# A graph network on one core: bounded scatters and gathers, their waits, and the order of the first pass's rounds

## The chip, the cores and the metric

One Trainium2 chip, one of its cores. The metric is the device time of one execution in microseconds (us). The engines are TensorE (PE; its weight loads are PEld), VectorE (DVE), ScalarE (ACT), GpSimd (POOL) and SyncE (SP).

## What is computed

The reference takes 12,500 nodes of 32 features and 200,000 edges (sorted by their target) through four layers, each followed by a residual and a layer norm:

```
x = _layernorm(x + _L0_gnn_ref(x, edge_index, edge_weight1, edge_attr_3, edge_attr_5, L0_gnn_W))
x = _layernorm(x + _L1_gnn_ref(src, dst, x, ...))     # two Chebyshev blocks, then GAT attention
x = _layernorm(x + _L2_gnn_ref(x, src, dst, edge_attr_3, edge_attr_10, edge_weight, W1, W2))
x = _layernorm(x + _L3_gnn_ref(x, edge_index))        # sum over edges of x[src]
```

Each layer takes `x[src]` (and some `x[dst]`), computes a message for each edge, and sums the messages by target. The plain sums of rows (four in layer L1, `unnL`, and one in L3) are done as matmuls with the adjacency matrix. In L0, in the attention and in L2 each edge has a message of its own; there the rows of the sources are gathered.

## The kernel before, in words

Edges lie in [128 partitions, T = 1568 columns]; one column is 128 edges. Nodes lie in [128, NJ = 98, 32]. A chunk is 56 columns, so there are 28 chunks.

**The adjacency matrix** is 8 bits a cell, in DRAM (`adj`), zeroed in L0. Each edge writes its cell, by 1568 scatters of one byte a row (`scatter_cells`, line 800, no bound). An edge whose cell is written by a later one goes to a spare region behind the cells. The scatters of the chunks 0 to 5 and 20 to 27 (`PACED`) are held: each waits until the one two before it has landed. Those of the chunks 6 to 19 are not. The 1568 scatters come in this order: 336 (`HEAD`) at the end of L0's block, right behind its gathers; 24 behind the 98 row fetches of the norm stage; 760 at the start of the first dense pass (`cheb0a`), up to `PAUSE` = 1120; then the 56 gathers of `extra_i`; then the last 448.

**A dense pass** (`dense_pass`, line 593) multiplies the matrix with the table. It runs 11 rounds of up to 12 chunks of cells; a round is 7 slices, each loaded by SP into a ring of four buffers and used by 84 matmuls a node group (line 657). Rounds 0 to 2 hold the blocks of edges of nodes with many edges (`over`), the rest holds cells by node. In the first pass a round can only be loaded when enough chunks of scatters have landed (semaphore `scattered`). The order is `AS_READY`: 0, 3, 4, 5, 6, 7, 1, 8, 9, 2, 10. Rounds 2 and 10 need all 28 chunks; what rounds 3 to 9 need is worked out on the chip. When round 2 (`OV_R`) has been evicted, ACT turns `over` through DRAM, DVE adds it to the gathered `sums` and scans (lines 751 to 755), POOL scatters 56 columns of the result to `ov_rows` (line 700), ACT loads them back, and PE and DVE finish the pass block by block (lines 640 and 734, then 1373 to 1400).

**L2's pass** (`l2_pass`) works on one chunk at a time. POOL gathers the 56 columns of `z_l` for a chunk ahead of its use, two buffers in turn. Each pair of gathers (`PAIR = 2`) has one of two semaphores, and the first of a pair waits for the landing of the pair two before it: at most four are in flight. ACT takes a chunk's rows (`take`, lines 2229 and 2230) when all 56 have landed, and everything of the chunk on PE and DVE stands behind that. DVE works in pairs of products (lines 2394 and 2397), with an addition of products after every second pair (line 2404) and other work between.

Of the kernel before, what the change touches and what calls it, by code (L numbers as in the profile page):

```python
# [21 lines left out]
I32 = mybir.dt.int32  # L22
U8 = mybir.dt.uint8
F8 = mybir.dt.float8e3
ALU = mybir.AluOpType
# [3 lines left out]
P = 128  # L29
# [9 lines left out]
HL, HR = 2 * GRP, GRP  # L39
# [25 lines left out]
def gnn_kernel(nc, x, src, dst, emb_t, attr3, attr5, edge_w, edge_w1, l0_w, lam, cheb_w, cheb_b,  # L65
               gat_ws, gat_bs, gat_wd, gat_bd, gat_attn, w1, w2, out):
    NJ = x.shape[1]
    T = src.shape[1]
    ROWS = P * NJ
    EP = P * T  # L70
# [9 lines left out]
    CHUNKS = BT + NJ  # L80
    ROUNDS = [list(range(c, min(c + RC, CHUNKS))) for c in range(0, CHUNKS, RC)]
    CELLS = CHUNKS * P * ROWS
    SPARE = -(-CELLS // 2 ** 18) * 2 ** 18
    assert EP <= 2 ** 18
    LAST_W = len(ROUNDS[-1])
    LAST_C = ROUNDS[-1][0]
    assert NJ % RUN == 0 and all((c * 171) >> 11 == c // RC for c in range(CHUNKS))
# [3 lines left out]
    HEAD, NEXT, PAUSE = 6 * GRP, 6 * GRP + 24, (BT - 8) * GRP  # L91
    PACED = [*range(HEAD // GRP), *range(PAUSE // GRP, BT)]
    UNPACED = [c for c in range(BT) if c not in PACED]
    PAIR = 2
    assert GRP % 2 == 0 and C_MSG % (2 * PAIR) == 0
    GROUPS = [(4 * g, min(4, NJ - 4 * g)) for g in range(-(-NJ // 4))]

# [1 line left out]
    with top:  # L99
# [19 lines left out]
        table = nc.dram_tensor("table", [ROWS, D], F32).ap()  # L119
# [3 lines left out]
        start_rows = nc.dram_tensor("start_rows", [EP, D], F32).ap()  # L123
        hidden = nc.dram_tensor("hidden", [P, T, 16], F32).ap()
        unit = nc.dram_tensor("unit", [P, T // C_MSG, 3, C_MSG], F32).ap()
        adj = nc.dram_tensor("adj", [SPARE + EP, 1], U8).ap()
        adj_flat = adj.rearrange("n a -> (n a)")
        ov_rows = nc.dram_tensor("ov_rows", [ROWS, D], F32).ap()
        over_rows = nc.dram_tensor("over_rows", [P * BT, D], F32).ap()
# [26 lines left out]
        sq = keep("sq", [P, NJ, D])  # L156
# [13 lines left out]

        key = spread[:, 0:TX].bitcast(I32)
        own_cell = sq[:].rearrange("p j f -> p (j f)")[:, 0:T].bitcast(I32)
        spare = sq[:].rearrange("p j f -> p (j f)")[:, T:2 * T].bitcast(I32)
        repeat = agg[:, 0:T // 2].bitcast(BF16)
        later = agg[:, T // 2:T].bitcast(BF16)
        equal = agg[:, T:T + (T + GRP) // 2].bitcast(BF16)
# [12 lines left out]
        keys_made = signal("keys_made")  # L189
# [32 lines left out]
        def row_gather(pool, dest, table_ap, index):  # L222
            return pool.indirect_dma_start(out=dest, out_offset=None, in_=table_ap,  # L223
                                           in_offset=bass.IndirectOffsetOnAxis(ap=index, axis=0))
# [343 lines left out]
        OV_R = (BT - 1) // RC  # L568
        PLAIN = list(range(N_R))
        by_node = PLAIN[OV_R + 1:N_R - 1]  # L570
        AS_READY = [0, *by_node[:5], *range(1, OV_R), *by_node[5:], OV_R, N_R - 1]
        assert sorted(AS_READY) == PLAIN
        N_DYN = len(by_node)
        DYN0 = RC * (OV_R + 2) - 1 - BT
# [14 lines left out]
        def dense_pass(tag, number, table_sb, back, cells, finish, more=False, normed=None, scatters=None):  # L589
# [9 lines left out]
            with ExitStack() as st:  # L599
# [12 lines left out]
                with nc.Block() as block:  # L612
# [68 lines left out]
                    @block.gpsimd  # L681
                    def _(pool):
                        if scatters:
                            cell, worth = scatters
                            scatter_cells(pool, cell, worth, NEXT, PAUSE)
                        pool.wait_ge(rows_out, at(rows_out, 16))
                        pool.wait_ge(sums_blank, at(sums_blank, 1))
                        for t in range(NS):
                            if t and t % 2 == 0 and not scatters:
                                pool.wait_ge(cells_used, LOAD0 + t // 2)  # L690
                            pool.indirect_dma_start(out=sums[:, t, :], out_offset=None, in_=dense_rows,
                                                    in_offset=bass.IndirectOffsetOnAxis(ap=extra_i[:, t:t + 1], axis=0),
                                                    bounds_check=ROWS - 1, oob_is_err=False).then_inc(extra_in, 16)
                        if scatters:
                            scatter_cells(pool, cell, worth, PAUSE, T)
                        pool.wait_ge(over_summed, at(over_summed, 1))
                        for t in range(NS):
                            if t and t % 2 == 0 and not scatters:
                                pool.wait_ge(cells_used, LOAD0 + (OV_R + 1) * SLICES + t // 2)
                            pool.indirect_dma_start(out=ov_rows, out_offset=bass.IndirectOffsetOnAxis(ap=orow_i[:, t:t + 1], axis=0),  # L700
                                                    in_=sums[:, t, :], in_offset=None, bounds_check=ROWS - 1,
                                                    oob_is_err=False).then_inc(over_out, 16)
# [86 lines left out]
        def scatter_cells(pool, cell, worth, first, last):  # L789

            for t in range(first, last):
                c = t // GRP
                if c in PACED:
                    n = PACED.index(c) * GRP + t % GRP
                    done = paced_out[n % 2]
                    if n >= 2:
                        pool.wait_ge(done, 16 * (n // 2))
                else:
                    done = adj_out[UNPACED.index(c) % 2]
                pool.indirect_dma_start(out=adj, out_offset=bass.IndirectOffsetOnAxis(ap=cell[:, t:t + 1], axis=0),  # L800
                                        in_=worth[:, t:t + 1].bitcast(U8), in_offset=None).then_inc(done, 16)
                if c and t % GRP == (2 if c in PACED and c - 1 in PACED else GRP - 1):
                    chunk_landed(pool, c - 1)
            if last == T:
                chunk_landed(pool, BT - 1)

        def l0_pass(lo_f, hi_f, cell, worth):
# [11 lines left out]
            with ExitStack() as st:  # L819
# [69 lines left out]
                REP = 12  # L889
                assert FILL * P * n_chunks == CELLS and FILL % REP == 0 and FILL // REP <= CH * D * 4  # L890
                blank = zeros[:].bitcast(U8)[:, 0:FILL // REP].rearrange("p (a n) -> p a n", a=1).to_broadcast([P, REP, FILL // REP])
                adj_fill = adj_flat[0:CELLS].rearrange("(p c a n) -> p c a n", p=P, c=n_chunks, a=REP)
                assert GRP == 2 * n_chunks
                wcol = stat[:].rearrange("p j f -> p (j f)")[:, 0:24]
                flat_rows = rows[1][:].rearrange("p t f -> p (t f)")
# [36 lines left out]
                with nc.Block() as block:  # L932
# [48 lines left out]
                    @block.gpsimd  # L981
                    def _(pool):
                        nc.gpsimd.memset(wd[:], 0.0)
                        nc.gpsimd.memset(zeros[:], 0.0).then_inc(s_pool, 1)
                        nc.gpsimd.memset(zero_b[:], 0.0)
                        nc.gpsimd.iota(spare, [[1, T]], base=0, channel_multiplier=T)
                        nc.gpsimd.affine_select(out=lower[:], in_=ones[:], compare_op=ALU.is_ge, fill=0.0,
                                                base=0, pattern=[[1, P]], channel_multiplier=-1).then_inc(s_pool, 1)
                        for c in range(n_chunks):
                            b = c % 2  # L990
                            pool.wait_ge(loaded[b], at(loaded[b], 64 * (c // 2 + 1)))
                            for t in range(CH):
                                row_gather(pool, rows[b][:, t, :], table_l0, idx[b][:, t:t + 1]).then_inc(gathered[b], 16)
                        pool.wait_ge(adj_zero, 16 * n_chunks)
                        pool.wait_ge(cells_turned, 32)
                        scatter_cells(pool, cell, worth, 0, HEAD)

                    @block.vector
                    def _(v):
# [56 lines left out]
                        def cells_of_edges(link):  # L1056

                            link(V.tensor_scalar(equal[:, 0:T], repeat, float(CAP - 1), 1.0, ALU.min, ALU.add))
                            link(V.tensor_scalar(own_worth[:], equal[:, 0:T], 0.25, None, ALU.mult, saturate=False))
                            own = key[:, HL:HL + T]  # L1060
                            link(V.tensor_scalar(own_cell, later, 1.0, -1.0, ALU.min, ALU.mult))
                            link(V.tensor_scalar(own, own, 2, None, ALU.logical_shift_left))
                            link(V.tensor_scalar(own, own, 2, None, ALU.logical_shift_right))
                            link(V.tensor_scalar(spare, spare, SPARE, None, ALU.bitwise_or))
                            link(V.tensor_tensor(spare, spare, own, ALU.bitwise_xor))
                            link(V.tensor_tensor(spare, spare, own_cell, ALU.bitwise_and))
                            V.tensor_tensor(own_cell, spare, own, ALU.bitwise_xor).then_inc(keys_made, 1)

                        def one_chunk(c, b, times, first=False, last=False):
                            link, count = chain(v, s_v, start + c * LINKS)  # L1070
# [815 lines left out]
        def l2_pass():  # L1886
# [12 lines left out]
            with ExitStack() as st:  # L1899
# [98 lines left out]
                with nc.Block() as block:  # L1998
# [80 lines left out]
                    @block.gpsimd  # L2079
                    def _(pool):  # L2080
                        row_gather(pool, fill[:], table, first_row[:]).then_inc(s_agg, 16)
                        for c in range(NC):
                            b = c % 2
                            pool.wait_ge(idx_in[b], 16 * (c // 2 + 1))
                            for t in range(CH):
                                n = (c * CH + t) // PAIR
                                if t % PAIR == 0 and n >= 2:
                                    pool.wait_ge(gathered[n % 2], 16 * PAIR * (n // 2))
                                row_gather(pool, z[b][:, t, :], table, idx[b][:, t:t + 1]).then_inc(gathered[n % 2], 16)

                    @block.tensor
                    def _(pe):
# [480 lines left out]
```

## Time and profile before

| | us |
|---|---|
| three timed runs | 12621.44, 12596.07, 12621.07 (median 12621.07) |
| the profiled execution, its own time | 12597.89 |
| its span, first to last instruction | 12596.2 |
| granted TensorE clock, mean | 0.709 |
| POOL busy | 7699.8 (61%) |
| PE busy | 5473.6 (43%) |
| DVE busy | 5164.9 (41%) |

The span is 1.7 us under the execution's own time. Busy shares are means over stages: L0 with the scatters behind it reaches to about 2710 us, the first dense pass to 4915, the attention begins near 6930, L2's pass runs from 9221 to about 11760, and the last layer ends the program. "issue" as a releaser means that the engine waited for nothing that the profile shows.

### The profile page before, as it was taken

What the parts mean: (1) busy time and instruction counts of PE and PEld (TensorE: products, weight loads), DVE (VectorE), ACT (ScalarE), POOL (GpSimd) and SP (SyncE); (2) the same over time, 40 slices, a digit from 0 to 9 for tenths busy, and PEclk for the clock granted to TensorE, in tenths of its full rate; (3) what the DMA queues carried; (4) which work ended last, traced back from release to release, by engine and by line L of the source; (5) the groups of instructions that cost most, each with busy time, mean ns of one, the idle gap of its engine ahead of it and who ended that gap; (6) DMA issues with size and microseconds to landing.
All of it is one profiled execution on the core that took longest, in us unless ns stands there. A gap on an engine that the chain in (4) does not pass through costs nothing. (4 is left out here: it accounts for less than half of the span.)

```text
span 12596.2 us, 188013 instructions
## 1 busy us (share of the span) xinstructions
PE 5473.6 (43%) x81726; PEld 5009.4 (40%) x81726; DVE 5164.9 (41%) x5510; ACT 2172.8 (17%) x3067; POOL 7699.8 (61%) x7343
## 2 busy tenths in 40 slices
PE   1000000220221436989996000000029999999689
PEld 0000000210221435989995000000028778777579
DVE  4445555861000002111111233323339999999711
ACT  1111111000000000000000121212125555555300
POOL 5777777777777553111113777777677877787340
PEclk5555555555665768989996555555569999999899
DMA  5555555100321436979994111111111111111189
GB/s 186 171 171 171 171 171 171 24 5 6 111 74 62 185 136 241 371 271 367 352 369 125 37 43 37 44 37 44 23 27 36 43 36 43 36 43 35 40 305 347
DMA packets 533467, 1628.65 MB, mean 129 GB/s; under 512 B 249113, under 2 KB 331537, under 8 KB 441169
## 3 DMA queue, kind: packets, MB, share of 16 engines
q1 hardware_dynamic: 260992, 1373.93, 29.1%
q0 software_dynamic: 234368, 154.18, 6.9%
q10 hardware_dynamic: 37328, 88.94, 1.9%
q8 instruction: 639, 10.47, 0.3%
q14 instruction: 140, 1.14, 0.0%
HBM read 1265.79 MB, written 355.70 MB: 129 GB/s over the span
## 5 line engine op out<-in xcount | busy, mean ns | idle before, releaser
L223 POOL DMA_INDIRECT z_l<-table,idx_l x1568 | 1956.4, 1248 | 517.5 <-issue 478.4
L223 POOL DMA_INDIRECT g_l<-table_l,idx_l x1568 | 1653.2, 1054 | 508.9 <-issue 500.9
L800 POOL DMA_INDIRECT adj<-worth,cell x1568 | 1530.1, 976 | 660.8 <-issue 473.4
L223 POOL DMA_INDIRECT g_gat<-table,idx_gat x1568 | 1482.5, 945 | 513.1 <-issue 499.5
L2125 PE MATMUL p_t<-prod,ident 128*128 128x192 f32 x9464 | 1756.5, 336 | 16.8 <-ACT agg L2187 8.1
L2125 PEld LDWEIGHTS p_t<-prod,ident 128*128 128x128 f32 x9464 | 1547.2, 193 | 82.6 <-issue 17.0
L657 PE MATMUL acc_cheb0a<-parts_cheb0a,cells_cheb 128*128 128x96 bf16 x12348 | 547.7, 208 | 1438.8 <-DMA cells_cheb<-adj 1417.8
L657 PEld LDWEIGHTS acc_cheb0a<-parts_cheb0a,cells_cheb 128*128 128x128 fp8e3 x12348 | 541.5, 99 | 1446.2 <-issue 883.6
L1213 PE MATMUL p_h<-wd,emb_s 80*128 80x128 f32 x392 | 104.1, 444 | 2007.8 <-ACT hid L1271 1840.2
L1787 PE MATMUL pr<-diag,ones 128*128 128x256 f32 x2 | 1.2, 715 | 2112.9 <-DVE diag L1805 2112.9
L1213 PEld LDWEIGHTS p_h<-wd,emb_s 80*128 80x128 f32 x392 | 87.8, 327 | 2024.1 <-ACT hid L1271 1848.4
L1787 PEld LDWEIGHTS pr<-diag,ones 128*128 128x128 f32 x2 | 0.5, 312 | 2113.2 <-DVE diag L1805 2113.2
L2394 DVE TENSOR_TENSOR prod<-p_t,h_l 128x768 f32<-128x768 f32 x784 | 743.7, 949 | 106.9 <-PE p_t L2114 68.3
L2397 DVE TENSOR_TENSOR prod<-p_t,xv 128x768 f32<-128x768 f32 x784 | 742.0, 946 | 0.0
L539 ACT ACTIVATE xt_mix<-pt_mix 128x384 f32<-128x384 f32 (+3 forms) x75 | 31.5, 420 | 3951.6 <-PE pt_mix L516 3951.6
L657 PE MATMUL acc_l<-parts_l,cells_l 128*128 128x96 bf16 x12348 | 536.3, 206 | 76.3 <-DVE parts_l L716 45.4
L657 PEld LDWEIGHTS acc_l<-parts_l,cells_l 128*128 128x128 fp8e3 x12348 | 529.9, 98 | 86.9 <-issue 82.6
L657 PE MATMUL acc_cheb1b<-parts_cheb1b,cells_cheb 128*128 128x96 bf16 x12348 | 537.0, 206 | 39.1 <-issue 26.3
L657 PE MATMUL acc_cheb0b<-parts_cheb0b,cells_cheb 128*128 128x96 bf16 x12348 | 535.0, 206 | 40.0 <-issue 21.8
L657 PE MATMUL acc_cheb1a<-parts_cheb1a,cells_cheb 128*128 128x96 bf16 x12348 | 535.5, 206 | 34.9 <-issue 24.7
L657 PEld LDWEIGHTS acc_cheb1b<-parts_cheb1b,cells_cheb 128*128 128x128 fp8e3 x12348 | 530.2, 98 | 48.8 <-issue 45.1
L657 PEld LDWEIGHTS acc_cheb0b<-parts_cheb0b,cells_cheb 128*128 128x128 fp8e3 x12348 | 528.8, 98 | 50.3 <-issue 45.7
(474 smaller groups left out, 10460.3 us busy)
## 6 DMA issues: line engine op xcount, KB each, us to landing
cells_cheb<-adj SPq DMA_DIRECT2D x560, 1344.0 KB
adj<-zeros SPq DMA_DIRECT2D x28, 7056.0 KB, 26.1
cells_l<-adj SPq DMA_DIRECT2D x140, 1344.0 KB
cells_cheb<-adj SPq DMA_DIRECT2D x56, 672.0 KB
gat_rows<-prod_gat ACTq DMA_DIRECT2D x28, 952.0 KB, 3.8
g_l<-table_l,idx_l POOLq DMA_INDIRECT x1568, 2.6
start_rows<-zeros SPq DMA_DIRECT2D x28, 896.0 KB, 4.3
scanned_rows<-msg_l ACTq DMA_DIRECT2D x28, 896.0 KB, 9.7
```

The lines of the kernel that those rows point to most:

```text
L223: return pool.indirect_dma_start(out=dest, out_offset=None, in_=table_ap, in_offset=bass.IndirectOffsetOnAxis(ap=index, axis=0))
L539: nc.scalar.activation(xt[g % 2][0:nj * D, 0:n_srcs * P], pt[g % 2][0:nj * D, 0:n_srcs * P], ACT.Copy).then_inc(s_xt, 1)
L657: last = nc.tensor.matmul(acc[t % 2][:, c // HELD, h * 3 * D:(h + 1) * 3 * D], cells[n % SLOTS][:, (i * m + c) * P:(i * m + c + 1) * P], m ...
L800: pool.indirect_dma_start(out=adj, out_offset=bass.IndirectOffsetOnAxis(ap=cell[:, t:t + 1], axis=0), in_=worth[:, t:t + 1].bitcast(U8), i ...
L1213: last = nc.tensor.matmul(p_h[:, g * P:(g + 1) * P], emb_s[b][:, (g0 + g) * P:(g0 + g + 1) * P], wd[:], start=True, stop=True)
L1787: nc.tensor.matmul(pr[:].rearrange("p a q -> p (a q)"), ones[:], diag[:].rearrange("p a q -> p (a q)"), start=True, stop=True).then_inc(s_ ...
L2125: last = nc.tensor.matmul(p_sum6, ident[:], prod[prod_buffer(b, q)][:, :, k, :], start=(k == 0), stop=(k == kept - 1))
L2394: V.tensor_tensor(into[:, :, :, 0:24], scalar_pair(k).rearrange("p t (k f) -> p t k f", k=16), h_b, ALU.mult)
L2397: V.tensor_tensor(into.rearrange("p t u (i w) -> p (t u) i w", w=M)[:, :, 3:6, :], w_uw, x_ui, ALU.mult).then_inc(t_used, 1)
```

## The change

The scatters of cells carry a bound (`CELLS - 1`); the spare region is gone, and an edge whose cell is written by a later one gets bit 28 in its index, which lies over the bound. L2's gathers carry a bound too. `PAIR` is 1: each gather waits for the landing of the one two before it.
```diff
-    SPARE = -(-CELLS // 2 ** 18) * 2 ** 18
-    assert EP <= 2 ** 18
-    PAIR = 2
+    PAIR = 1
-        adj = nc.dram_tensor("adj", [SPARE + EP, 1], U8).ap()
+        adj = nc.dram_tensor("adj", [CELLS, 1], U8).ap()
-        AS_READY = [0, *by_node[:5], *range(1, OV_R), *by_node[5:], OV_R, N_R - 1]
+        AS_READY = [0, *by_node[:5], *range(1, OV_R), *by_node[5:-1], OV_R, by_node[-1], N_R - 1]
...
-                            scatter_cells(pool, cell, worth, NEXT, PAUSE)
+                            scatter_cells(pool, cell, worth, NEXT, T)
...
-                        if scatters:
-                            scatter_cells(pool, cell, worth, PAUSE, T)
...
                 pool.indirect_dma_start(out=adj, out_offset=bass.IndirectOffsetOnAxis(ap=cell[:, t:t + 1], axis=0),
-                                        in_=worth[:, t:t + 1].bitcast(U8), in_offset=None).then_inc(done, 16)
+                                        in_=worth[:, t:t + 1].bitcast(U8), in_offset=None, bounds_check=CELLS - 1,
+                                        oob_is_err=False).then_inc(done, 16)
...
-                        nc.gpsimd.iota(spare, [[1, T]], base=0, channel_multiplier=T)
...
-                            own = key[:, HL:HL + T]
-                            link(V.tensor_scalar(own_cell, later, 1.0, -1.0, ALU.min, ALU.mult))
-                            link(V.tensor_scalar(own, own, 2, None, ALU.logical_shift_left))
-                            link(V.tensor_scalar(own, own, 2, None, ALU.logical_shift_right))
-                            link(V.tensor_scalar(spare, spare, SPARE, None, ALU.bitwise_or))
-                            link(V.tensor_tensor(spare, spare, own, ALU.bitwise_xor))
-                            link(V.tensor_tensor(spare, spare, own_cell, ALU.bitwise_and))
-                            V.tensor_tensor(own_cell, spare, own, ALU.bitwise_xor).then_inc(keys_made, 1)
+                            link(V.tensor_scalar(own_cell, later, 1.0, float(2 ** 28), ALU.min, ALU.mult))
+                            link(V.tensor_tensor(own_cell, own_cell, key[:, HL:HL + T], ALU.bitwise_or))
+                            link(V.tensor_scalar(own_cell, own_cell, 2, None, ALU.logical_shift_left))
+                            V.tensor_scalar(own_cell, own_cell, 2, None, ALU.logical_shift_right).then_inc(keys_made, 1)
...
                                 if t % PAIR == 0 and n >= 2:
                                     pool.wait_ge(gathered[n % 2], 16 * PAIR * (n // 2))
-                                row_gather(pool, z[b][:, t, :], table, idx[b][:, t:t + 1]).then_inc(gathered[n % 2], 16)
+                                pool.indirect_dma_start(out=z[b][:, t, :], out_offset=None, in_=table,
+                                                        in_offset=bass.IndirectOffsetOnAxis(ap=idx[b][:, t:t + 1], axis=0),
+                                                        bounds_check=ROWS - 1, oob_is_err=False).then_inc(gathered[n % 2], 16)
```

## Rows read from the trace of the kernel before

**Rows 1.** Groups of instructions, 9300 to 11700 us: line, operation | busy, mean ns | idle before.

```profile
L223 POOL DMA_INDIRECT z_l<-table,idx_l x1509 | 1899.2, 1259 | 497.6 <-issue 461.3 <-DMA z_l<-table,idx_l 36.2
...
L2229 ACT ACTIVATE zsf<-z_l 128x448 f32<-128x448 f32 x27 | 15.6, 579 | 158.2 <-issue 112.1 <-DMA z_l<-table,idx_l 46.0
```

**Rows 2.** The tile z_l: duration min/median/max, first and last start.

```profile
L223 POOL DMA_INDIRECT z_l<-table,idx_l x1568: 939/947/2802, 9222.3 to 11694.4; - x196
L2229 ACT ACTIVATE zsf<-z_l x28: 575/576/597, 9296.8 to 11697.3; 128x448 f32<-128x448 f32 x28
```

**Rows 3.** Groups of POOL: 2256 to 2711 us, 2891 to 3874, 3947 to 4661.

```profile
L800 POOL DMA_INDIRECT adj<-worth,cell x336 | 331.5, 986 | 123.0 <-issue 100.2 <-DMA adj<-worth,cell 22.9
...
L800 POOL DMA_INDIRECT adj<-worth,cell x760 | 740.3, 974 | 252.4 <-issue 242.6 <-POOLq L1324 9.8
...
L800 POOL DMA_INDIRECT adj<-worth,cell x448 | 434.8, 971 | 278.0 <-DMA adj<-worth,cell 154.7 <-issue 123.3
```

**Rows 4.** Line 800, the whole program: idle until, us, how often.

```profile
  DMA adj<-worth,cell: 177.6, 80
```

**Rows 5.** Line 1378 in the attention's preparation: bounded scatters and their MOVEs.

```profile
L1378 POOLq MOVE  x98: 29/29/29, 6799.1 to 6909.2; - x98
L1378 POOL DMA_INDIRECT start_rows<-both_mix,start_i x98: 981/984/994, 6799.9 to 6924.9; - x98
DMA to landing us min/median/max: 2.1/2.1/6.5
```

**Rows 6.** Timeline, two waits that stand at a MOVE: start, duration, instruction.

```profile
6798.65 0.42 DVE L550 TENSOR_TENSOR both_mix<-po_mix,gbias_mix 128x256 f32<-128x256 f32 x1 [2.39 <-PE po_mix L524]
...
6799.88 0.98 POOL L1378 DMA_INDIRECT start_rows<-both_mix,start_i  x1 [368.48 <-DVE both_mix L550]
...
4799.64 5.59 DVE L755 TENSOR_TENSOR_SCAN sums_cheb0a<-osame,sums_cheb0a 128x56 f32<-128x56 f32 x32
...
4806.02 3.54 POOL L700 DMA_INDIRECT ov_rows<-sums_cheb0a,orow_i  x1 [145.90 <-DVE sums_cheb0a L755]
```

**Rows 7.** Timeline of the end of L0's block.

```profile
2702.91 0.35 DVE L1198 SCALAR_TENSOR_TENSOR w_vec<-g_l,stat 96x128 bf16<-96x128 bf16 x1
...
2709.53 0.97 POOL L800 DMA_INDIRECT adj<-worth,cell  x1 [0.30 <-issue]
```

**Rows 8.** Windows with cell loads: POOL busy in line 800 (count), clock, DMA share, GB/s.

```profile
4100.00:4150.00 50.00, 16.06 (x17) 0.95 0.90 356
4300.00:4350.00 50.00, 14.34 (x15) 1.00 0.95 348
```

**Rows 9.** Timeline of PE in the first pass: first trains of rounds, with the idle time before.

```profile
3865.28 16.99 PE L657 MATMUL acc_cheb0a<-parts_cheb0a,cells_cheb 128*128 128x96 bf16 x353 [159.16 <-DMA cells_cheb<-adj]
...
4667.60 17.14 PE L657 MATMUL acc_cheb0a<-parts_cheb0a,cells_cheb 128*128 128x96 bf16 x359 [122.01 <-DMA cells_cheb<-adj]
```

**Rows 10.** Line 691 in the first pass: bounded gathers.

```profile
L691 POOL DMA_INDIRECT sums_cheb0a<-dense_rows,extra_i x56: 993/999/1051, 3874.6 to 3946.3; - x56
```

**Rows 11.** Timeline of DVE at the end of the first pass.

```profile
4774.15 0.56 DVE L724 TENSOR_REDUCE over_cheb0a<-acc_cheb0a 128x128 f32<-128x384 f32 x1 [51.44 <-PE acc_cheb0a L657]
...
4888.39 0.62 DVE L734 TENSOR_TENSOR back<-back,crossed_cheb0a 128x448 f32<-128x448 f32 x1 [78.97 <-DMA back<-ov_rows]
```

**Rows 12.** The attention's gathers, without bound or wait.

```profile
L223 POOL DMA_INDIRECT g_gat<-table,idx_gat x1568: 939/945/997, 6940.8 to 8921.9; - x196
DMA to landing us min/median/max: 2.2/2.4/4.4
```

**Rows 13.** Timeline of POOL and DVE in L2's pass.

```profile
10028.54 0.56 DVE L2404 TENSOR_TENSOR prod<-prod 128x384 f32<-128x384 f32 x1
10029.01 1.55 DVE L2431 TENSOR_TENSOR zf<-zf,agg 128x1344 f32<-128x1344 f32 x1
10029.15 2.24 POOL L223 DMA_INDIRECT z_l<-table,idx_l  x1 [0.30 <-issue]
...
10031.35 0.95 DVE L2397 TENSOR_TENSOR prod<-p_t,xv 128x768 f32<-128x768 f32 x1
```

More of the change, by code:

```diff
@@ L172, in gnn_kernel @@
         own_cell = sq[:].rearrange("p j f -> p (j f)")[:, 0:T].bitcast(I32)
-        spare = sq[:].rearrange("p j f -> p (j f)")[:, T:2 * T].bitcast(I32)
         repeat = agg[:, 0:T // 2].bitcast(BF16)
@@ L891, in l0_pass @@
                 blank = zeros[:].bitcast(U8)[:, 0:FILL // REP].rearrange("p (a n) -> p a n", a=1).to_broadcast([P, REP, FILL // REP])
-                adj_fill = adj_flat[0:CELLS].rearrange("(p c a n) -> p c a n", p=P, c=n_chunks, a=REP)
+                adj_fill = adj_flat.rearrange("(p c a n) -> p c a n", p=P, c=n_chunks, a=REP)
                 assert GRP == 2 * n_chunks
```

## The prediction

> **What bounds the kernel now.** I read the page first for the engine that is busiest, then the groups of each stage for what its next stage waits for, then the timeline where two engines meet.
>
> POOL issues the indirect DMAs one after another, and wherever many stand in a row it is the bound. In L2's pass a chunk costs POOL 56 gathers. The tile z_l shows 1568 gathers from 9222.3 to 11694.4, so 2473 us, 1.577 each; and ACT takes a chunk's rows every (11697.3 - 9296.8) / 27 = 88.9 us, which is 56 x 1.577 = 88.3 [rows 2]. ACT waits 158 us for these rows between 9300 and 11700 [rows 1]. So the pass runs at POOL's pace, and PE, ACT and DVE stand about 5 us a chunk behind it. A gather is busy 1.259 us on average against a median of 0.947 [rows 1, 2]: some are held up. The timeline shows how: one takes 2.24 us and ends 0.04 us after DVE starts line 2397; from its start to then DVE ran lines 2404, 2431 and 2394 without a pause [rows 13]. In the attention, with other work on DVE, none takes over 0.997 us [rows 12].
>
> In the scatters the unheld period is 1.273 us (0.97 busy, 0.30 issue). The 336 at the head take 331.5 + 123.0 = 454.5 us, the 448 held ones in the first pass 434.8 + 278.0 = 712.8 us [rows 3]. L0's block ends with a scatter at 2710.5, when DVE has been done since 2703.3 [rows 7]: POOL sets its end.
>
> **The price of a bound.** A bounded gather takes 0.999 against 0.945, so 0.053 more [rows 10, 12]; a bounded scatter 0.984 against 0.971, 0.013 more [rows 3, 5]. The MOVE is not on POOL's path as long as nothing is awaited: bounded scatters follow each other in (6924.9 - 6799.9) / 97 = 1.289 us [rows 5].
>
> **The price of the wait's place.** When a wait stands at the MOVE, an idle POOL starts the DMA late: DVE line 550 ends at 6799.07 and the DMA starts at 6799.88, 0.81 later; line 755 ends at 4805.23, the DMA starts at 4806.02, 0.79 later [rows 6]. I take 0.79. What a wait at the DMA itself costs I can bound: a held scatter waits for the one two before it, landings come 2.1 after the start [rows 5], two periods are 2.55, and only 80 of 784 had to wait [rows 4]. So it is 0.45 at most. At the MOVE the chain of every second DMA becomes 2.1 + 0.79 = 2.89 us for two, 1.445 each: it is now longer than POOL's own 1.289, so the wait is met each time, not one time in ten.
>
> The Trainium skill (DMA: Bandwidth & Descriptors, Anatomy of one DMA — SWDGE (gpsimd) path) puts the sequencer's dispatch at some 50 ns and nearly all of a DMA's fixed time behind it, at the write's receipt. By it a wait one instruction earlier costs next to nothing. The two rows of a late start stand against it.
>
> **Head: 336 held scatters.** They cost 454.5 now, 26 over 336 x 1.275 (first ones and waits). New: 336 x 1.445 + 26 = 511.5. DVE has no part in it, POOL is last already: +57. Behind it the barrier, the 98 fetches and 24 unheld scatters are as before.
>
> **First pass.** Its end hangs on POOL's last scatter, X. 784 unheld scatters x 0.013 = +10. The 56 gathers leave the stretch before X: (3946.3 - 3874.6) / 55 x 56 = 73, so -73 [rows 10]. The held 448: under cell loads POOL gets off 17 or 15 scatters in 50 us, 3.1 us each [rows 8], that is 6.2 a pair of landing and wait; the present surplus of 712.8 - 571 = 142 us is then some 77 scatters under loads and 240 us. With 0.35 to 0.5 more a wait a pair takes 6.7. One more load now falls on held scatters: the round whose matmuls start at 3865.28 [rows 9] ran beside the 56 gathers, which wait for nothing; about 50 us. So (240 + 50) / 3.4 = 85 scatters in 290 us, and 363 x 1.445 = 525: 815, +102. X moves by +10 - 73 + 102 = +39.
>
> Behind X: the last scatter ends at 4660.1 and the next round's matmuls start at 4667.60 [rows 9]; that is round 9, so round 9 needed all the scatters, and putting round 2 ahead of it costs no wait. Now: round 9, then round 2 evicted at 4774.15, one round of 53 us later [rows 11], the scan done at 4805.23, 145 after X [rows 6]. New: round 2 is evicted at X + 61 (4774.15 less a round of 53), and its scan starts 25 us later as now (4774.15 to 4799.64), at X + 87; the gathers are issued by X + 73 and landed some us later, before it. The scan ends at X + 93: -52. POOL's 56 scatters and the load back then end at X + 176 where they ended at 4888.39, X + 228 [rows 11]; PE with round 9 and the half round 10 (53 + 27) is done near X + 145, so POOL still sets the end. The pass as a whole: 39 - 52 = -13. What it costs if round 9 needed fewer chunks: nothing, it would have started sooner than 4667.60.
>
> **L2: 1568 held gathers.** Landing comes 2.4 after the start without a bound [rows 12], so 2.45 with; 2.45 + 0.79 = 3.24 for two, 1.62 each, 2540 us if DVE holds nothing up. Today it holds up (1.259 - 0.945) x 1509 = 474 us [rows 1, 12]. Today such a hold delays POOL by its full length. In the new chain a hold b delays the gather two on by b, and the next by b less the 0.32 that POOL idles before it (1.62 - 1.30): b - 0.16 on average, which for holds of 1 us is 83% of it: 394. DVE does the same work in a longer time, so fewer gathers meet it: x 2473/2880 = 339. Sum 2540 + 339 = 2879, against 2473: +406. Lower end: the shortest landing (2.2) and no holds, 1568 x 1.52 = 2383, -90. Upper end: all 474, and landings of L2 longer than 2.45 by 0.15 on average, because slow ones (up to 4.4 [rows 12]), which four in flight hide today, now all count: 2540 + 474 + 118 = 3132, +660. I take +406, nearer to the middle as holds are seen in the trace. Behind POOL: ACT's `take`, so PE and DVE, each chunk 14 us later; nothing of theirs becomes late.
>
> The Trainium skill (SBUF — State Buffer, Who interferes with whom) says a DVE instruction with at most one SBUF input, outside its 2-port modes, leaves POOL alone. Here the hold lasts through line 2394, which reads PSUM and one SBUF tile, to the start of line 2397: the row goes further than the rule. By the rule each hold is 0.9 shorter, which is the no-hold end.
>
> **The rest.** The DVE instructions taken out, the iota and the smaller tensor lie beside POOL's gathers of L0: nothing. Were that cover gone they would gain some 5 us.
>
> **Sum,** against the profiled execution's 12597.9: 57 - 13 + 406 = +450, 13048. The median of the runs is 23 higher, the profiled one is among the lowest; I say 13045.
>
> **Rivals.**
> 1. The wait at the MOVE costs no more than at the DMA (0.45 at most, in place of 0.79). Then scatters stay at 1.29 and the pass gains: head +5, first pass 10 - 73 + 10 - 52 = -105, L2 1568 x (2.45 + 0.45)/2 = 2274 + 394 = 2668, +195. Sum +95: 12693. For it: the MOVE runs on the sequencer and takes 29 ns [rows 5]. Against: both late starts in rows 6. 10%.
> 2. The other side, faster: holds vanish, because an idle POOL starts its gathers at other points of DVE's round, and landings are the shortest seen. L2 -90, head +57, pass -13: -46, 12552. It decides if the mean from start to start falls under 1.55. For it: the median gather is not held up today [rows 2]. Against: DVE holds recur all through a chunk. 6%.
> 3. The slack of PE's side is larger than the waits show, so L2's 406 are partly hidden: +44 plus half, 12845. Against it the agreement of 88.3 and 88.9 [rows 2]. 6%.
> 4. The change does as computed, but landings in L2 are slow, the upper end above: 57 - 13 + 660 = +704, 13300. 8%.
> My forecast has 70%.
>
> **Range and chances.** It reaches from 12700 (rival 1) to 13270; the likeliest case alone spans 12900 to 13250. Within 0.2% (25 us), what a measurement of this kernel can tell from no change: 2%. Faster 6%, slower 92%.
>
> **What would show it.** In the new profile: held scatters at 1.44 from start to start, idle 0.45 before each; z_l with idle of 0.5 or more before nearly each, named DMA z_l; 1568 of them in some 2880 us; `take` every 103 us; line 755 of the first pass ending about 93 us after the last scatter. Wrong if idle before a held scatter stays at 0.30, or z_l takes under 2600 us.

## The result, and the profile after

The changed kernel takes 13170.16 us (median of 8 runs, 13160.5 to 13185.53), the kernel before 12624.15 (8 runs): 1.0433 times as long, 95% interval 1.0422 to 1.0444. That is 546 us more; 424 to 450 was forecast, with a range to 13270. The profiled execution after spans 13184.9 us, at the top of its runs, the one before was at the bottom of its own; so the two traces lie 589 us apart, and 43 of these are the runs' own scatter.

Where the time went, from trace to trace:

| stretch | before | after | difference |
|---|---|---|---|
| head, 336 held scatters | 454.5 [rows 3] | 523.3 | +69 |
| 760 unheld scatters, 2891 / 2960 us on | 992.7 [rows 3] | 1003.1 | +10 |
| 56 gathers ahead of the last scatter | 73 [rows 10] | moved | -73 |
| the last 448 scatters | 712.8 [rows 3] | 823.7 | +111 |
| last scatter to end of the scan (line 755, now 750) | 145 [rows 6] | 113 | -32 |
| last scatter to the first `back` addition | 228 [rows 11] | 196 | -32 |
| z_l, first start to last start | 2472 [rows 2] | 2953 | +481 |

The two rows behind the last scatter show the same 32 us, so the rows add up to 566. Of the other 23, 21 lie in the three dense passes behind the first, whose instructions the change leaves as they are; what makes them longer is not shown.

Groups of POOL after: 2255 to 2780 us, 2959 to 3953, 3953 to 4777 (line, operation | busy, mean ns | idle before).

```profile
L795 POOL DMA_INDIRECT adj<-worth,cell x336 | 332.1, 988 | 191.2 <-issue 158.9 <-DMA adj<-worth,cell 32.3
...
L795 POOL DMA_INDIRECT adj<-worth,cell x760 | 750.4, 987 | 252.7 <-issue 242.9 <-POOLq L1315 9.9
...
L795 POOL DMA_INDIRECT adj<-worth,cell x448 | 440.3, 983 | 383.4 <-issue 199.6 <-DMA adj<-worth,cell 183.8
```

Against [rows 3] the busy time of a scatter has hardly moved (0.986 to 0.988, 0.971 to 0.983). The idle time has: 123 to 191 in the head, 278 to 383 in the 448. In the 760 unheld ones it is the same 252, with a MOVE in front of each. So the price is in the waits, and neither in the bounded DMA (10 us over those 760) nor in the MOVE itself. The timeline of the head after shows what a wait at the MOVE looks like in each instance (start, duration, idle before):

```profile
2400.62 0.98 POOL L795 DMA_INDIRECT adj<-worth,cell  x1 [0.63 <-issue]
2401.95 0.98 POOL L795 DMA_INDIRECT adj<-worth,cell  x1 [0.35 <-issue]
2403.53 0.98 POOL L795 DMA_INDIRECT adj<-worth,cell  x1 [0.61 <-issue]
2404.88 0.98 POOL L795 DMA_INDIRECT adj<-worth,cell  x1 [0.36 <-issue]
```

From the first to the third is 2.91 us: the chain of landing and MOVE, forecast at 2.89 for two. The profile calls the idle time "issue" although it is a wait. By the semaphores' updates in the trace, the last update of a landing comes 0.78 us before the start of the DMA that waits for it (in the median over the head), too early to be found as what ended the idle time.

The tile z_l after: durations, first and last start, ACT's takings of the rows, and idle time by what ended it.

```profile
L2080 POOL DMA_INDIRECT z_l<-table,idx_l x1568: 991/998/2785, 9329.3 to 12282.1; - x196
L2222 ACT ACTIVATE zsf<-z_l x28: 575/575/576, 9424.4 to 12284.6; 128x448 f32<-128x448 f32 x28
...
  DMA z_l<-table,idx_l: 904.6, 694
...
  ACT zsf L2222: 718.9, 28
```

The last row is who waited for the gathers: ACT, 719 us over all 28 chunks. It takes a chunk's rows every (12284.6 - 9424.4) / 27 = 105.9 us; 56 gathers of 1.883 are 105.5. Before it was 88.9 and 88.3 [rows 2]. PE shows the same from its side: its idle time in front of line 2106 (2113 before), which needs what ACT has taken, is now 683.8 us in place of 236.6.

### The profile page after: what moved, and what is told of

Same layout as the page of the kernel before. It is cut to its first block and busy times, and to the rows that moved or that the text cites. A ratio compares the mean times of both kernels' runs of the same rounds, so it can differ in the third digit from the quotient of the medians.

```text
span 13184.9 us, 191145 instructions
## 1 busy us (share of the span) xinstructions
PE 5500.4 (42%) x81726; PEld 5043.6 (38%) x81726; DVE 5166.9 (39%) x5507; ACT 2171.4 (16%) x3067; POOL 7608.9 (58%) x7342
## 5 line engine op out<-in xcount | busy, mean ns | idle before, releaser
L2080 POOL DMA_INDIRECT z_l<-table,idx_l x1568 | 1851.5, 1181 | 1103.1 <-DMA z_l<-table,idx_l 748.3
L2106 PE MATMUL p_t<-w_terms,spread 128*128 128x384 f16 x1568 | 443.8, 335 | 683.8 <-ACT agg L2176 619.5
L654 PEld LDWEIGHTS acc_cheb1a<-parts_cheb1a,cells_cheb 128*128 128x128 fp8e3 x12348 | 532.7, 98 | 51.0 <-issue 47.6
```

The source lines that it names most:

```text
L654: last = nc.tensor.matmul(acc[t % 2][:, c // HELD, h * 3 * D:(h + 1) * 3 * D], cells[n % SLOTS][:, (i * m + c) * P:(i * m + c + 1) * P], m ...
L2080: pool.indirect_dma_start(out=z[b][:, t, :], out_offset=None, in_=table, in_offset=bass.IndirectOffsetOnAxis(ap=idx[b][:, t:t + 1], axis=0 ...
L2106: nc.tensor.matmul(scalar_part(k, t), zt[q % 2][:, tile * P:(tile + 1) * P], w_terms[:], start=True, stop=True)
```

## The experiments

All changes below are to the kernel before, if nothing else is said. Ratios are to runs of the kernel before on the same chip; spans of z_l run from the first start to the last start.

**L2's part alone.**

```diff
-    PAIR = 2
+    PAIR = 1
-                                row_gather(pool, z[b][:, t, :], table, idx[b][:, t:t + 1]).then_inc(gathered[n % 2], 16)
+                                pool.indirect_dma_start(..., bounds_check=ROWS - 1, oob_is_err=False).then_inc(gathered[n % 2], 16)
```

> The kernel before with L2's part of the change alone: its gathers bounded, two in flight, the wait at the MOVE. My theory (the chain of landing and MOVE sets the pace): z_l spans 2954 us as in the changed kernel, +480 against before, and everything else stays, so the ratio is 1.036 to 1.039. Rival A (the scatters' change disturbs L2, or the chip ran slow in that profile): z_l spans clearly less than 2900.

Ratio 1.0347 (1.033 to 1.0365), +436 us; z_l spans 2903. The ratio is a little under what was expected, and z_l 50 us shorter than in the changed kernel. The attention's gathers, alike in both programs, land 2.3 us after their start in this trace and 2.4 in that of the changed kernel: the two ran on different chips. Unrounded the medians are 2.305 and 2.381. 0.075 less in a landing is 0.0375 less a gather in a chain of two, an estimate of 59 us over 1568. That rules out rival A (z_l clearly under 2900). So L2's part is four fifths of the loss, and it doesn't need the scatters' part.

**The depth alone.**

```diff
-    PAIR = 2
+    PAIR = 1
```

> The kernel before with PAIR = 1 alone: gathers unbounded, two in flight, the wait at the DMA itself. My theory: the wait costs 0.26 to 0.45 there in place of 0.79, so a pair of gathers takes 2.4 + 0.26 to 0.45 plus slow landings and holds by DVE: z_l spans 2580 to 2700 us, +110 to +230. Rival B (two in flight alone makes the loss, wherever the wait stands): 2900 to 2950. Rival C (the place alone makes it, the depth nothing): 2473, no change.

Ratio 1.0099 (1.0081 to 1.0116), +122 us.

**Bound and depth, without the MOVE.** The bound is set in a register once, so each DMA follows the last with nothing between, and its wait is its own.

```diff
+                        limit = pool.to_reg(ROWS - 1)
                         row_gather(pool, fill[:], table, first_row[:]).then_inc(s_agg, 16)
...
-                                row_gather(pool, z[b][:, t, :], table, idx[b][:, t:t + 1]).then_inc(gathered[n % 2], 16)
+                                pool.indirect_dma_start(..., bounds_check=limit, oob_is_err=False).then_inc(gathered[n % 2], 16)
```

(and `PAIR = 1`.)

> L2's gathers bounded and two in flight, but the bound set in a register once ahead of all gathers, so that no MOVE stands before each and the wait is the DMA's own. My theory: 30 to 80 us over the unbounded one with the wait at the DMA (0.053 a gather at most), z_l 2600 to 2760 us, some 200 to 300 under the one with the MOVEs. Rival D (the bounded DMA itself starts late after a wait, not the MOVE): 2900 to 2950.

Ratio 1.013 (1.0113 to 1.0147), +173 us.

**Bound and MOVE, four in flight.** `PAIR` stays 2.

> L2's gathers bounded, four in flight as before, the waits at the MOVE. My theory: the wait is for the gather three before, 2.45 + 0.79 = 3.24 against three periods of 1.30 = 3.9, so it is met only where a landing is slow: z_l spans 2480 to 2600 us, +10 to +130. Rival C (a wait at the MOVE costs each time, at any depth): half of the gathers wait, 2700 or more.

Ratio 1.0046 (1.0029 to 1.0062), +61 us.

The tile z_l in the traces of the four (durations, first and last start). Bound, MOVE and depth together:

```profile
L2089 POOL DMA_INDIRECT z_l<-table,idx_l x1568: 992/999/2794, 9229.9 to 12132.7; - x196
...
  DMA z_l<-table,idx_l: 830.5, 661
```

The depth alone:

```profile
L223 POOL DMA_INDIRECT z_l<-table,idx_l x1568: 938/944/2719, 9218.6 to 11831.5; - x196
```

Bound in a register, two in flight:

```profile
L2090 POOL DMA_INDIRECT z_l<-table,idx_l x1568: 992/1000/2733, 9237.8 to 11886.6; - x196
```

Bound and MOVE, four in flight:

```profile
L2089 POOL DMA_INDIRECT z_l<-table,idx_l x1568: 992/1000/2718, 9231.8 to 11780.5; - x196
```

POOL's time in them, split into the gathers' own durations and what lies between them:

| kernel | timed | z_l span | gathers busy | between them |
|---|---|---|---|---|
| before (trace of another chip) | | 2472 | 1956 | 516 |
| depth alone | +122 | 2613 | 1871 | 742 |
| depth, bound in a register | +173 | 2649 | 1936 | 713 |
| depth, bound, wait at the MOVE | +436 | 2903 | 1855 | 1048 |
| four in flight, bound, wait at the MOVE | +61 | 2549 | 2019 | 530 |

Step by step: the depth alone is +141, the bound on top of it +36, and the wait at the MOVE in place of the DMA +254, which is 0.16 a gather or 0.32 a chain of two. With four in flight the bound, the MOVEs and the waits at them together are +77, of which 62 are the longer gathers (0.053 x 1568 = 83 by estimate) and 14 the time between them. That ends rival B (the depth alone makes the loss), rival C (the place alone) and rival D (the bounded DMA starts late): most of the loss takes the wait at the MOVE and two in flight together. The kernel with the register has no MOVE left in its trace in front of its gathers; the one with all three shows 1568 of them. A kernel with a MOVE in front of each gather and the wait at the DMA behind it was not run.

The semaphores' updates in the traces show the price of the place itself. With the wait at the MOVE a gather starts 0.755 us after the landing that it waits for (median; the shortest is 0.754), with the wait at the DMA never less than 0.258 after it.

**The scatters' bound alone.** Order of work as before; the spare region stays, the bound lies over it.

```diff
-                                        in_=worth[:, t:t + 1].bitcast(U8), in_offset=None).then_inc(done, 16)
+                                        in_=worth[:, t:t + 1].bitcast(U8), in_offset=None, bounds_check=SPARE + EP - 1,
+                                        oob_is_err=False).then_inc(done, 16)
```

> The kernel before with the scatters bounded (bound over the spare region, so no row is left out), the held ones waiting at the MOVE; order of work as before. My theory: head 454 to 520 (+57 to +70), the 448 held ones 712 to about 780 (+70; the load that falls on them in the changed kernel stays beside the gathers here), unheld +10: the time +140 to +155. Rival E (held scatters cost nothing where cell loads gate the rounds): the head's +65 alone.

Ratio 1.014 (1.0123 to 1.0157), +172 us, somewhat more than expected: the head takes 519.0, so +65, and the last 448 take 797.5, so +85 in place of +70. Rival E (the head alone) falls.

**The same with the bound in a register,** `limit = pool.to_reg(SPARE + EP - 1)` ahead of the loop and `bounds_check=limit`.

> As the last, the bound set in a register once ahead of each run of scatters, so that the wait stands at the DMA itself. My theory: only the bound's 0.013 a scatter is left, +20 us in all and held scatters at 1.29. Rival (the bounded DMA starts late after a wait): as the one with the MOVEs.

Ratio 1.0014 (1.0004 to 1.0023), +21 us. The last 448 scatters as a group (line, operation | busy, mean ns | idle before), with MOVEs, 4023 to 4823 us:

```profile
L800 POOL DMA_INDIRECT adj<-worth,cell x448 | 440.6, 983 | 356.9 <-issue 201.9 <-DMA adj<-worth,cell 155.0
```

And with the register, 3958 to 4678 us:

```profile
L801 POOL DMA_INDIRECT adj<-worth,cell x448 | 440.0, 982 | 278.7 <-DMA adj<-worth,cell 155.9 <-issue 122.8
```

Busy time is the same to 0.6 us, and so are the waits that a slow landing causes (155.0, 155.9). What differs is the "issue" part, 201.9 against 122.8: the wait at the MOVE costs 79 us.

**The order alone.** Round 2 ahead of round 9, the 56 gathers behind the last scatter, no bounds.

```diff
-        AS_READY = [0, *by_node[:5], *range(1, OV_R), *by_node[5:], OV_R, N_R - 1]
+        AS_READY = [0, *by_node[:5], *range(1, OV_R), *by_node[5:-1], OV_R, by_node[-1], N_R - 1]
-                            scatter_cells(pool, cell, worth, NEXT, PAUSE)
+                            scatter_cells(pool, cell, worth, NEXT, T)
...
-                        if scatters:
-                            scatter_cells(pool, cell, worth, PAUSE, T)
```

> The order's part of the change alone: round 2 ahead of round 9, and the 56 gathers behind the last scatter; no bounds. My theory: the last scatter comes 73 us earlier less some 30 to 50 for the cell load that now falls on held scatters; behind it the scan ends 114 us after the last scatter, as in the changed kernel, in place of 146. The time falls by 55 to 75. Rival F (the order is worth nothing, as POOL's scatters of sums end the pass anyway): no change.

Ratio 0.9927 (0.9911 to 0.9944), -90 us, where 55 to 75 was expected. The last scatter ends 44 us earlier: 73 for the gathers, less 27 for the load that now falls on held scatters (739.8 in place of 712.8). Behind it the scan ends after 111 us in place of 145. Together that is 78 us in the trace; the timed runs allow 71 to 112. So one part of the change is good, and rival F falls. The whole is 436 + 172 - 90 = 518 of the 546 measured; the other 28 are less than the three intervals leave open (some 20 us each way for every part).

**L2 without waits.** A semaphore for each buffer, as in the attention, and no wait among the gathers.

```diff
-                                n = (c * CH + t) // PAIR
-                                if t % PAIR == 0 and n >= 2:
-                                    pool.wait_ge(gathered[n % 2], 16 * PAIR * (n // 2))
-                                row_gather(pool, z[b][:, t, :], table, idx[b][:, t:t + 1]).then_inc(gathered[n % 2], 16)
+                                row_gather(pool, z[b][:, t, :], table, idx[b][:, t:t + 1]).then_inc(gathered[b], 16)
...
-                            for k in range(2):
-                                act.wait_ge(gathered[k], 8 * CH * (c + 1))
+                            act.wait_ge(gathered[b], 16 * CH * (c // 2 + 1))
```

> The kernel before, L2's gathers without any wait among them (a semaphore for each buffer, as in the attention). My theory: POOL's own pace and DVE's holds set the time already, only the 36 us of waits go: z_l 2440 to 2473 us, the time 0 to 30 lower. Rival G (the waits keep the DMA rings short, and without them gathers get slower): z_l over 2500.

Ratio 0.9979 (0.997 to 0.9989), -22 us; z_l spans 2454. Rival G falls: the waits kept nothing short that slows a gather.

**The changed kernel without L2's addition on DVE,**

```diff
-                            V.tensor_tensor(of[:, :, 0:some, :], of[:, :, 0:some, :], of[:, :, 16 - some:16, :], ALU.add).then_inc(units_added, 1)
+                            v.sem_inc(units_added, 1)
```

> The changed kernel without L2's addition of products on DVE (line 2397 of it, line 2404 before): that part of the sum is left out, so its output is not the reference's. My theory (holds come from DVE's instructions with two SBUF inputs, this one the most frequent, and are carried on by the chain): the excess of z_l over its unheld duration falls from 287 us to under 150 and its span from 2954 to 2780 to 2880. Rival H (the holds do not pass into the chain, they lie in its idle time): the excess falls, the span stays over 2920.

It leaves that part of the sum out, so its output is not the reference's. It has a single execution and no interval: z_l goes from 9315.8 to 12187.2, 2871 in place of 2953.

```profile
L2080 POOL DMA_INDIRECT z_l<-table,idx_l x1568: 994/998/2771, 9315.8 to 12187.2; - x196
```

The summed excess of the gathers over their median falls from 287 to 194 us, so by 93 (not to under 150 as expected: the other instructions of DVE hold gathers too), and the span by 81. So most of a hold passes into the chain, 81 of 93 us by this one execution, and rival H falls.

**Versions faster than both.** The order and L2 without waits together; the same with the head's scatters not held; the same with no scatter held.

> The order's part together with L2's gathers without waits, no bounds. If the two add up: -90 and -22 give 12500, ratio 0.991.

Ratio 0.9909 (0.9892 to 0.9925), 12504.8 us: the two parts add.

```diff
-    PACED = [*range(HEAD // GRP), *range(PAUSE // GRP, BT)]
+    PACED = [*range(PAUSE // GRP, BT)]
```

> As best_order, with the scatters of the first chunks not held either. The head then takes 336 x 1.275 + 5 = 433 in place of 454: -20 more.

Ratio 0.9895 (0.9879 to 0.9912), 12486.5 us. The head goes in 436.5 us in place of 457.6. The two intervals overlap, so the timed runs alone do not tell this kernel from the one ahead; their 18 us agree with the 21 of the two heads.

```diff
-    PACED = [*range(HEAD // GRP), *range(PAUSE // GRP, BT)]
+    PACED = []
```

> As best_order, with no scatter held anywhere. The last 448 go at POOL's 1.275 under cell loads too: 571 in place of 739 us, -168, and the head -20. Against it: a chunk is told as landed one chunk (71 us) later, and many scatters queue behind cell loads, so their landing comes late. I expect the last scatter 150 to 170 us earlier and the time 80 to 170 lower than best_order. Rival I (the rounds, not POOL, set the end once POOL is that fast): 0 to 60 lower.

Ratio 0.9769 (0.9752 to 0.9785), 12328.6 us: 286 under the kernel before on the same chip, and 176 under the first of these versions, a little more than the 80 to 170 that were expected. The last 448 scatters in its trace (group of 3857 to 4441 us):

```profile
L798 POOL DMA_INDIRECT adj<-worth,cell x448 | 433.8, 968 | 149.9 <-issue 149.9
```

Two stretches of it with cell loads, the scatters alone (length, their busy time and count, granted clock, busy share of the DMAs, GB/s):

```profile
4069.00:4119.00 50.00, 37.97 (x40) 0.94 0.92 349
4369.00:4419.00 50.00, 38.11 (x40) 0.97 0.77 279
```

583.7 us in place of 737.7 in the first of these versions, where they are held. With DMAs 92 and 77% busy POOL still sends off 40 scatters in 50 us, where the held ones managed 15 to 17 [rows 8], and the gathers behind the last scatter, which wait for its landing, start 2.1 us after it ended, as they do in the changed kernel: the scatters that were not waited for had landed in the end as soon as the held ones. PE's idle time ahead of the round behind the last scatter is 28 us in place of 122 [rows 9]. Rival I falls: the last scatter ends 177 us earlier than in the first of these versions, and the time is 176 us less.

## Why the prediction was right

**The bound of each stretch.** Right. POOL sets L2's pace before and after (88.3 and 88.9, 105.5 and 105.9), the end of L0's block, and the end of the first pass.

**The price of the wait's place.** Right in mechanism, and near in size. 0.79 + 2.1 was forecast for two scatters, 2.91 measured; from landing to start it is 0.78 in the head and 0.755 in L2. The four kernels in L2 show it without a model: 254 us for the wait at the MOVE at two in flight, with the same bound and depth. Rival 1 (the MOVE costs no more than the wait at the DMA, 12693) falls. The Trainium skill's small dispatch time (DMA: Bandwidth & Descriptors, Anatomy of one DMA — SWDGE (gpsimd) path) is not what a wait at a MOVE costs here: 79 us over 448 scatters is 0.18 each, 0.35 a chain of two.

**Head.** Forecast +57, measured +69: 9 of the 12 are longer waits for slow landings (32 us now, 23 before).

**First pass ahead of the last scatter.** Forecast +39, measured +48: the held 448 +111 in place of +102. In two stretches of 50 us with cell loads POOL sends off 13 and 14 scatters, where the forecast's 3.4 us each make 15. That one more load would fall on held scatters is shown by the order alone: 27 us, unbounded.

**Behind the last scatter.** Forecast -52, measured -32. The failed step is "its scan starts 25 us later as now". DVE's timeline after:

```profile
4838.99 0.56 DVE L719 TENSOR_REDUCE over_cheb0a<-acc_cheb0a 128x128 f32<-128x384 f32 x1 [195.50 <-PE acc_cheb0a L654]
...
4883.30 1.09 DVE L748 TENSOR_TENSOR sums_cheb0a<-sums_cheb0a,over_cheb0a 128x896 f32<-128x896 f32 x1 [23.17 <-DMA over_cheb0a<-over_rows]
```

44 us from eviction to the addition that needs the turned rows, where it was 25. Of ACT's two DMAs of `over` through DRAM it is the write: it is issued at 4840.45 and the read, which waits for it, at 4877.80. These are 37 us, where it was 15 (4775.60 to 4790.75).

```profile
4840.45 0.38 ACTq L669 DMA_DIRECT2D over_rows<-over_cheb0a  x1
4877.80 0.34 ACTq L671 DMA_DIRECT2D over_cheb0a<-over_rows  x1
```

The new order makes it: in the eight traces with the old order this write takes 14 to 17 us, in the six with the new one 23 to 37. That it is so because the loads of a whole round (9) are still to come beside it, where before only the half round 10 was left, is argued and not shown; the DMAs are 96% busy or more beside this write in both traces, before and after.

**L2.** Forecast +406, measured +481 between the traces, and +436 in the timed runs of that part alone. The chain of two without holds was forecast at 3.24 us. Of its terms, 339 us of holds and the unchanged duration of landings were both off, in opposite directions.

The holds: today's 474 us became 287 in the trace after, where 408 (474 x 0.86) had been put in. Before, 578 gathers took over 0.05 us more than the median, after, 402: POOL's gathers met DVE less often than the forecast had it. With the forecast's 83% that pass into the chain (81 of 93 measured), 238 us of the span are holds, not 339.

The landings: 2953 - 2540 - 238 = 175 us is left, for which the forecast had a term (118) in its upper end alone. By the semaphores' updates in the trace after, gathers that are not held land 2.58 us after their start on average (median 2.44), where 2.45 had been put in, and the next but one starts 0.755 later, where 0.79 had been put in. So the chain without holds is (2.58 + 0.755) / 2 x 1568 = 2615 in place of 2540: 75 of the 175. The other 100 stay open. The run of the depth alone speaks for slow landings too: there a landing of 2.3 and a start 0.26 later are 2.56, hardly longer than two periods of the attention's gathers (2.53), and yet 141 us are lost.

The two errors, 101 too much and 175 too little, nearly met, and that was luck: the +406 is nearer to the measured value than its terms are.

**What holds a gather.** Here the prediction misread its row. It says that the hold lasts through line 2394, which reads one SBUF tile, and so goes further than the Trainium skill's rule (SBUF — State Buffer, Who interferes with whom). The trace before has gathers with the same hold and no line 2394 beside them:

```profile
10071.63 1.56 DVE L2404 TENSOR_TENSOR prod<-prod 128x1344 f32<-128x1344 f32 x1
10071.76 2.25 POOL L223 DMA_INDIRECT z_l<-table,idx_l  x1 [0.30 <-issue]
10074.49 0.96 DVE L2394 TENSOR_TENSOR prod<-p_t,h_l 128x768 f32<-128x768 f32 x1 [1.30 <-PE p_t L2125]
```

The gather ends at 10074.01, 0.82 us after line 2404 and before line 2394 begins. In the row of the prediction it ends at 10031.39, 0.83 after the end of line 2431 at 10030.56 [rows 13]; that line 2397 started then was chance. So it is with all 578 held gathers before: each ends 0.75 to 0.84 us after the end of a DVE instruction that reads two SBUF tiles and was running when the gather started. None is held by line 2394 or 2397, nor by such an instruction that begins after the gather's own start. So the rule of the Trainium skill agrees with this trace, and "by the rule each hold is 0.9 shorter" does not hold: the rule gives the whole hold. The sum was taken from the measured holds and is not touched by it.

**The rest.** DVE's shorter `cells_of_edges` and the iota gained nothing, as their cover said: the head's first scatter starts at 2255.9, within half a microsecond of where it was. For the dense passes behind the first nothing was forecast, and they gave +21.

**The sum.** Between the traces the forecast was 450 and the measured difference 589: 12 of the 139 too little lie in the head, 9 ahead of the last scatter, 20 behind it, 75 in L2 and 23 in the rest. All five miss to the same side.

**Rivals 2 to 4.** 2 (faster, holds vanish): holds went down by 40%, but the mean from start to start is 1.88, far from 1.55. 3 (hidden behind PE): with L2's part alone z_l is 431 us longer and the timed runs 436, so nothing is hidden. 4 (slow landings): in part, as above.

## What to carry to other kernels

Ask of each wait how many periods of its own engine lie between what it waits for and itself: a wait for the DMA two before is a chain of landing time plus start time over two, and more of either shows in full as soon as the chain is longer than two periods; with three between, the same instructions cost next to nothing (14 us between 1568 gathers). A bound on an indirect DMA is cheap if its register is set once ahead of the loop (+21 us over 1568 scatters, +50 over 1568 gathers at two in flight), and costs 172 us over the scatters where a MOVE carries the wait in front of each held one. And before such a wait is tuned, try the kernel without it: here no held scatter and no wait among gathers gave the fastest version, 2.3% under the kernel before.

## What the runs showed of the hardware

- Scatters sent off without waits under full cell loads (DMAs 92% busy) do not slow POOL: 0.968 us each, 40 in 50 us, and the gathers that wait for the last one's landing start 2.1 us after its end.
- An indirect DMA whose wait stands at a register MOVE ahead of it starts 0.755 us (gathers) or 0.78 us (scatters) after the landing; one that carries the wait itself starts 0.26 us after it at the earliest.
- Each of the 578 held gathers before had started while DVE ran an instruction with two SBUF inputs, and ended 0.75 to 0.84 us after the end of it. No gather was held by such an instruction that began after the gather's own start.
- The landing of the attention's gathers differs between chips by 0.1 us (2.3 and 2.4 after the start) in programs that are the same there. In a chain of two this is worth 50 to 60 us of this kernel by estimate (2903 and 2953 us of z_l), more than the scatter of its timed runs.
